# Reordered query stage and context split in a fused attention and expert kernel

**Profiler page.** The page is one execution under the profiler, slowest core; times in us unless marked ns, Lnnn a source line. Parts: engine busy times, 40 slices in busy tenths (PEclk is TensorE's granted clock), DMA queues, the critical chain, the costliest instruction groups (busy, mean ns, idle before and its releaser), DMA issues. The chain is left out here.

```text
span 2534.3 us, 52392 instructions
## 1 busy us (share of the span) xinstructions
PE 2305.5 (91%) x18157; PEld 2086.0 (82%) x18157; DVE 1626.9 (64%) x3971; ACT 1169.8 (46%) x2328; POOL 1191.3 (47%) x1176
## 2 busy tenths in 40 slices
PE   3699999997269995999999999679999999999999
PEld 2488888886269994888888888679999999999998
DVE  5467666666468874777777776665555555555555
ACT  2355555554157773555655655323333333333332
POOL 4345454443510005888888877533343433333343
PEclk9799999997589998999999999689999999999999
DMA  4555555542256653333333332000000000000001
GB/s 135 133 116 124 115 116 122 116 104 103 92 184 224 236 180 110 83 81 80 84 82 78 85 78 61 10 19 20 12 19 12 19 12 12 19 12 19 12 12 52
DMA packets 140220, 201.84 MB, mean 80 GB/s; under 512 B 43851, under 2 KB 121363, under 8 KB 134419
## 3 DMA queue, kind: packets, MB, share of 16 engines
q1 hardware_dynamic: 120530, 163.72, 24.0%
q0 software_dynamic: 19520, 35.91, 5.3%
HBM read 106.49 MB, written 23.59 MB: 51 GB/s over the span
## 5 line engine op out<-in xcount | busy, mean ns | idle before, releaser
L2031 POOL TENSOR_TENSOR e_hid_s<-e_hid,e_hid_s 128x512 fp32r<-128x512 f32 (+1 forms) x231 | 271.3, 1174 | 548.4 <-ACT e_hid_s L2090 548.4
L2059 DVE TENSOR_TENSOR e_hid<-e_sg,e_ps_u 128x512 f32<-128x512 f32 (+1 forms) x231 | 145.6, 630 | 379.7 <-ACT e_sg L2083 320.7
L884 POOL TENSOR_SCALAR a_prob<-a_prob,a_row_inv 100x361 f32<-100x361 f32 x256 | 305.7, 1196 | 105.4 <-DVE a_row_inv L933 97.6
L2043 DVE SCALAR_TENSOR_TENSOR all_acc<-e_ps_d,e_wt,all_acc 128x256 f32<-128x256 f32 x825 | 343.1, 476 | 1.2 <-PE e_ps_d L61 1.1
L353 DVE TENSOR_REDUCE a_neg_max<-a_ps_e 100x1 f32<-100x361 f32 x512 | 248.9, 527 | 131.0 <-PE a_ps_e L566 126.8
L2090 ACT CAST e_hid_s<-e_hid 128x512 fp32r<-128x512 f32 (+1 forms) x231 | 132.9, 575 | 339.0 <-DVE e_hid L2059 225.1
L61 PE MATMUL a_ps_x<-a_ctx_s,a_wk_s 128*128 128x362 f32 x1152 | 242.3, 347 | 26.2 <-DMA all_lower<-in_lower 18.7
L2083 ACT ACTIVATE e_sg<-e_ps_g 128x512 f32<-128x512 f32 (+1 forms) x231 | 127.7, 553 | 241.4 <-PE e_ps_g L61 241.4
L61 PEld LDWEIGHTS a_ps_x<-a_ctx_s,a_wk_s 128*128 128x128 f32 x1152 | 196.2, 196 | 36.5 <-issue 20.4
L925 DVE TENSOR_REDUCE a_neg_max<-a_ps_s 100x1 f32<-100x361 f32 x256 | 135.6, 530 | 140.4 <-PE a_ps_s L1119 137.6
L61 PE MATMUL a_ps_x<-a_wv_s,a_ctx_s 128*128 128x512 f32 (+3 forms) x960 | 215.5, 360 | 4.2 <-DVE a_kl L986 1.3
(11 more groups left out here) (229 smaller groups left out, 5001.2 us busy)
## 6 DMA issues: line engine op xcount, KB each, us to landing
w_w<-in_w SPq DMA_DIRECT2D x40, 1024.0 KB, 6.6
a_ks<-a_kl SPq DMA_DIRECT2D x256, 90.5 KB, 2.1
a_ks<-a_kt_s SPq DMA_DIRECT2D x256, 90.2 KB, 2.9
a_ctx<-in_ctx POOLq DMA_DIRECT2D x32, 361.0 KB, 4.4
a_ks<-a_kt_s POOLq DMA_DIRECT2D x128, 90.2 KB, 3.1
a_ctx<-in_ctx SPq DMA_DIRECT2D x32, 361.0 KB, 3.4
a_qs<-q_parts SPq DMA_DIRECT2D x96, 100.0 KB, 5.0
fe_w<-in_we SPq DMA_DIRECT2D x17, 384.0 KB, 3.1
```

The source lines that it names most:

```text
L884: nc.gpsimd.tensor_scalar(prob[n % 6][:, 0:NK], prob[n % 6][:, 0:NK], row_inv[:, b % 2, h:h + 1], None, ALU.mult).then_inc(n_ready, 1)
L2031: nc.gpsimd.tensor_tensor(hid_s[q][1][:, 0:cols], hid[q][:, 0:cols], hid_s[q][0][:, 0:cols].bitcast(F32), ALU.subtract).then_inc(hid_low, 1)
L2043: nc.vector.scalar_tensor_tensor(acc[:, t, :], ps_d[k][:, 0:D], wt[p][:, t:t + 1], acc[:, t, :], ALU.mult, ALU.add).then_inc(acc_ready, 1)
L2059: nc.vector.tensor_tensor(hid[q][:, 0:cols], sg[q][:, 0:cols], ps_u[q][:, 0:cols], ALU.mult).then_inc(hid_ready, 1)
```

**Old kernel.**

| what | value |
|---|---|
| time, three runs | 2532.78, 2543.42, 2547.05 us; median 2543.42 us |
| profiled execution | 2536.24 us, span 2534.3 us |
| TensorE busy | 2305.5 us, 91% of the span |
| VectorE, ScalarE, GpSimd busy | 1626.9, 1169.8, 1191.3 us |
| TensorE, 0 to 100 us | 1.83, 3.27, 6.88, 6.32, 3.77, 8.18, 7.76, 5.65, 1.65 us busy in the ten-us stretches from 10 us on |
| TensorE, 200 to 400 and 400 to 600 us | 191.07 and 193.34 us busy |

**Task.**

```python
def _L0_xattn_ref(Q, K, V, Wq, bq, Wk, bk, Wv, bv, Wo, bo):   # 16 heads of 16
    q = _split_heads(Q @ Wq.T + bq)
    k = _split_heads(K @ Wk.T + bk)
    v = _split_heads(V @ Wv.T + bv)
    scores = jnp.einsum('bhqd,bhkd->bhqk', q, k) * scale
    attn = jax.nn.softmax(scores, axis=-1)
    ctx = jnp.einsum('bhqk,bhkd->bhqd', attn, v)
    ...
    return ctx @ Wo.T + bo

def reference(x, ctx_1024, ...):        # x: 32 x 100 x 256, ctx_1024: 32 x 361 x 256
    x = x + _L0_xattn_ref(_layernorm(x, axis=-1), ctx_1024, ctx_1024, L0_xattn_Wq, ...)
    x = x + _L0_ffn_ref(_layernorm(x, axis=-1), ...)
    x = x + _L1_xattn_ref(_layernorm(x, axis=-1), ctx_1024, ...)
    x = x + _L1_ffn_ref(_layernorm(x, axis=-1), ...)
    return x
```

**Change tried.** In the query stage VectorE normalises two groups before the first projection and then always two groups ahead, into eight buffers that lie in the (still unused) probability tiles; the next statistics are taken after every other group. The scaling of `bq` moves behind the first normalisations. The K stacks are filled with zeros and ones by ScalarE (three copies of 128x3072, three of 2x2888) and no longer by GpSimd. The first batch's K, and the product of `bv` with `wo`, are computed inside query group 6, their stack copies are issued there, and the loop begins at iteration -1. In the loop ScalarE makes its half of the context split in step 0 and not 2, and GpSimd its half at the head of the iteration, ahead of `load_max(b, 1)`, with `add_bo` behind the issue of the low K part's copy.

```diff
--- before.py
+++ after.py
@@ -98,7 +98,7 @@
     PARTS_Q = (0, 1, 0)
     QB, XB = 4, 8
     QG, XG = NB // QB, NB // XB
-    PREPARED = {0: (0,), 1: (1,), 3: (2,), 5: (3,)}
+    FIRST_K = 6
 
     with ExitStack() as ctx:
         m = Memory(nc, ctx, "a0")
@@ -131,7 +131,8 @@
-        xn = [m.sb(f"xn{j}", [S, D]) for j in two]
+        xn = [prob_t[j // 2][0:S, j % 2 * D:j % 2 * D + D] for j in range(2 * QB)]
+        fill = m.sb("fill", [P, 2])
@@ -157,7 +158,8 @@
-        CLEARED = 14
+        fill_set, ks_cleared = m.sem("fill_set"), m.sem("ks_cleared")
+        CLEARED, KS_CLEARED = 8, 6
...
@@ -218,6 +221,8 @@
                                  q_s[g % 2][i][:, :, :].bitcast(F32)).then_inc(q_stored[g % 2], 16)
 
             for g in range(QG):
+                if g == FIRST_K:
+                    stack_k_high(0)
                 store_q(g)
                 if g == 4:
                     sp.wait_ge(q_stored[0], 32 * 3)
@@ -225,7 +230,7 @@
             for j in two:
                 sp.wait_ge(q_stored[j], 32 * QG // 2)
 
-            for b in range(-2, NB):
+            for b in range(-1, NB):
                 if b % 2 == 0 and b >= 0 and exists(b + 2):
                     load_q((b + 2) // 2)
                 if exists(b + 2):
@@ -233,23 +238,19 @@
 
         @block.gpsimd
         def _(pool):
+            nc.gpsimd.memset(fill[:, 0:1], 0.0).then_inc(fill_set, 1)
+            nc.gpsimd.memset(fill[:, 1:2], 1.0).then_inc(fill_set, 1)
             for j in two:
                 nc.gpsimd.memset(ctx_t[j][:, :, NK:NKE], 0.0).then_inc(cleared, 1)
-            for j in three:
-                nc.gpsimd.memset(ks[j][:, :, :].bitcast(F32), 0.0).then_inc(cleared, 1)
             for j in two:
                 nc.gpsimd.memset(v[j][:, :, :, :], 0.0).then_inc(cleared, 1)
             for j in two:
                 nc.gpsimd.memset(qs[j][:, :, :].bitcast(F32), 0.0).then_inc(cleared, 1)
-            pool.wait_ge(cleared, 9)
+            pool.wait_ge(cleared, 6)
             load_ctx(pool, 0)
             load_ctx(pool, 1)
             for j in two:
-                pool.wait_ge(cleared, 9 + j)
                 nc.gpsimd.memset(v[j][:, :, :, DK:DK + 1], 1.0).then_inc(cleared, 1)
-            for j in three:
-                pool.wait_ge(cleared, 11 + j)
-                nc.gpsimd.memset(ks[j][96:98, :, 0:NK].bitcast(F32), 1.0).then_inc(cleared, 1)
 
             def split_ctx(b):
                 pool.wait_ge(ctx_high, b + 1)
...
@@ -286,24 +288,21 @@
                 if exists(b + 4) and b + 4 >= 2:
                     pool.wait_ge(ctx_low, b + 3)
                     load_ctx(pool, b + 4)
+                if exists(b + 3):
+                    split_ctx(b + 3)
                 if exists(b):
                     load_max(b, 1)
+                if exists(b + 2):
+                    stack_k_low(b + 2)
                 if exists(b - 1):
                     if b == 1:
                         pool.wait_ge(bo_ready, 1)
                     add_bo(b - 1)
-                if exists(b + 2):
-                    stack_k_low(b + 2)
-                if exists(b + 3):
-                    split_ctx(b + 3)
                 if exists(b + 1):
                     load_max(b + 1, 0)
 
         @block.vector
         def _(dve):
-            dve.wait_ge(wq_loaded, 48)
-            nc.vector.tensor_scalar(bq[:, :], bq[:, :], DK ** -0.5, None, ALU.mult).then_inc(bq_ready, 1)
-
             def prepare(j):
                 of_j = slice(j * XB, (j + 1) * XB)
                 dve.wait_ge(x_loaded[j], 16)
@@ -320,9 +319,9 @@
                 dve.wait_ge(rstd_ready, j + 1)
 
             def normalise(b):
-                if b >= 2:
-                    dve.wait_ge(xt_done, b - 1)
-                nc.vector.tensor_scalar(xn[b % 2][:, :], x[:, b, :], q_mv[:, b, 0:1], q_rstd[:, b:b + 1],
+                if b >= 2 * QB:
+                    dve.wait_ge(xt_done, b - 2 * QB + 1)
+                nc.vector.tensor_scalar(xn[b % (2 * QB)][:, :], x[:, b, :], q_mv[:, b, 0:1], q_rstd[:, b:b + 1],
                                         ALU.subtract, ALU.mult).then_inc(xn_ready, 1)
 
             def q_lower(g):
@@ -332,18 +331,38 @@
                                                    q_s[g % 2][0][:, c, :].bitcast(F32), ALU.add, ALU.subtract
                                                    ).then_inc(q_low, 1)
 
-            for g in range(QG):
-                for j in PREPARED.get(g, ()):
-                    prepare(j)
+            def k_lower(b, c):
+                dve.wait_ge(k_high, 2 * b + c + 1)
+                if b >= 2 and c == 0:
+                    dve.wait_ge(k_low_stacked[(b - 2) % 3], LOW_STACKED * ((b - 2) // 3 + 1))
+                nc.vector.scalar_tensor_tensor(kt[b % 2][1][:, c, :], ps_x[:, 0:NKE], bk[:, c:c + 1],
+                                               kt[b % 2][0][:, c, :].bitcast(F32), ALU.add, ALU.subtract
+                                               ).then_inc(k_low, 1)
+
+            def normalise_group(g):
                 for k in range(QB):
                     normalise(g * QB + k)
-                if g >= 1:
-                    q_lower(g - 1)
-            q_lower(QG - 1)
-            dve.wait_ge(loaded, 16 * 4)
-            nc.vector.tensor_copy(bv_rows[:, :, :], bv[:, :].unsqueeze(2).to_broadcast([P, DC, S])).then_inc(bv_ready, 1)
-            dve.wait_ge(bo_done, 1)
-            nc.vector.tensor_tensor(bo[:, :], ps_x[0:S, 0:D], bo[:, :], ALU.add).then_inc(bo_ready, 1)
+
+            prepare(0)
+            normalise_group(0)
+            normalise_group(1)
+            dve.wait_ge(wq_loaded, 48)
+            nc.vector.tensor_scalar(bq[:, :], bq[:, :], DK ** -0.5, None, ALU.mult).then_inc(bq_ready, 1)
+            for g in range(QG):
+                if g % 2 == 0 and g // 2 + 1 < XG:
+                    prepare(g // 2 + 1)
+                q_lower(g)
+                if g + 2 < QG:
+                    normalise_group(g + 2)
+                if g == FIRST_K - 2:
+                    dve.wait_ge(loaded, 16 * 4)
+                    nc.vector.tensor_copy(bv_rows[:, :, :], bv[:, :].unsqueeze(2).to_broadcast([P, DC, S])
+                                          ).then_inc(bv_ready, 1)
+                if g == FIRST_K - 1:
+                    for c in range(DC):
+                        k_lower(0, c)
+                    dve.wait_ge(bo_done, 1)
+                    nc.vector.tensor_tensor(bo[:, :], ps_v[0:S, 0:D], bo[:, :], ALU.add).then_inc(bo_ready, 1)
 
             def reduce(b, h):
                 n = b * H + h
...
@@ -391,7 +402,7 @@
                 dve.wait_ge(x_ready, b + 1)
                 nc.vector.bn_stats(stats[:, b, :], x[:, b, :])
 
-            for b in range(-2, NB + 2):
+            for b in range(-1, NB + 2):
                 for s in range(PAIRS):
                     if s == 0 and exists(b - 2):
                         add_out(b - 2)
@@ -436,15 +447,37 @@
                     nc.scalar.activation(q_s[g % 2][0][:, c, :], q_bank(g, c), ACT.Identity,
                                          bias=bq[:, c:c + 1]).then_inc(q_high, 1)
 
-            act.wait_ge(bq_ready, 1)
+            def k_upper(b, c):
+                act.wait_ge(k_done, 2 * b + c + 1)
+                if b >= 2 and c == 0:
+                    act.wait_ge(k_high_stacked[(b - 2) % 3], HIGH_STACKED * ((b - 2) // 3 + 1))
+                nc.scalar.activation(kt[b % 2][0][:, c, :], ps_x[:, 0:NKE], ACT.Identity,
+                                     bias=bk[:, c:c + 1]).then_inc(k_high, 1)
+
+            act.wait_ge(fill_set, 2)
+            for j in three:
+                nc.scalar.copy(ks[j][:, :, :], fill[:, 0:1].unsqueeze(2).to_broadcast([P, PAIRS, NKP])
+                               ).then_inc(ks_cleared, 1)
+            deviations(0)
             for g in range(QG):
-                for j in PREPARED.get(g, ()):
-                    deviations(j)
                 for k in range(QB):
                     copy_normed(g * QB + k)
                     if k == 1 and g >= 1:
+                        if g == 1:
+                            act.wait_ge(bq_ready, 1)
                         q_upper(g - 1)
-                if g == 5:
+                    if k == 1 and g == FIRST_K:
+                        act.wait_ge(loaded, 16 * 4)
+                        for c in range(DC):
+                            k_upper(0, c)
+                        split_ctx(1)
+                if g % 2 == 0 and g // 2 + 1 < XG:
+                    deviations(g // 2 + 1)
+                if g < 3:
+                    act.wait_ge(ks_cleared, 3 + g)
+                    nc.scalar.copy(ks[g][96:98, :, 0:NK],
+                                   fill[96:98, 1:2].unsqueeze(2).to_broadcast([2, PAIRS, NK])).then_inc(ks_cleared, 1)
+                if g == 4:
                     act.wait_ge(wk_loaded, 16)
                     nc.scalar.copy(wk_s[0][:, :, :], wk_raw[:, :, :]).then_inc(w_high, 1)
                     act.wait_ge(cleared, CLEARED)
```

(36 more changed lines are left out.)

**After the run.** The kernel now needs 1.2% less time.

The changed kernel took 2510.05 us (four runs, 2506.07 to 2511.59), the kernel before 2543.49 us in the same comparison: a ratio of 0.9882, 95% interval 0.9861 to 0.9903. The gain is best put at 18 to 33 us. The profiled execution took 2510.87 us.

A forecast was written before the change was run, and what follows sets the result against it. Up to 100 us TensorE starved by VectorE and a serial chain, in the loop TensorE itself but for a short maxima wait. Query stage and first K 26 plus loop 14 made 40 us, so 2503 us, range 2486 to 2524.

The forecast's parts named there:

- 16 from the query stage: Query stage: tokens normalised ahead save 23 us; ScalarE's ones and remaining half rate cost some, leaving 16 us.
- 10 from the first K: Between last projection and first maxima product: of 19.1 us, 2.5 stay and 6.5 move into the query stage, gaining 10.
- 14 from the loop: Loop: scores wait 27.4 us for the maxima's copy; earlier splits cut about 1 us per wait, 14 us in all.
- the last q: After the query groups: 2.5 us of the time before the first maxima product stay for it.
- tokens normalised ahead remove both: Query stage: three TensorE idles of about 5.4 us and the half-rate projections after them go, 3 x 7.8 = 23 us.
- The half rate: Query stage: projections after idle waits take 5.36 us against 2.95; part of this stays at the start.
- The fills: ScalarE's stack fills: zeros at the start without other work; ones about 3.2 us each, some 5 us showing.
- The forecast rival: Loop: earlier splits cost each of 32 iterations 1 us or more, about 2545 us; no separate chance given.

**Why the prediction was right on the whole and wrong in two of its terms.**

The forecast was 2503 us for 2543 us, a gain of 40 us as 16 from the query stage, 10 from the first K and 14 from the loop, with a range of 2486 to 2524 us. Measured were 2510.05 us, a ratio of 0.9882 (33 us), and ratios of 0.9924 and 0.9927 (18 us) in two later comparisons. Direction and range held; the sum was too high because two of its terms were. That the time came so near to it is in part luck: at the two later ratios it would be 2524 to 2525 us, at the upper end of the range. Taken apart, the gain is 5 us from the query stage, 12 from the first K and 2 from the loop, which makes the 18 us of the later comparisons and not the 33 us of the first.

**The main cause is the first K inside the query groups.** With the query stage's part alone the kernel took 2529.85 us, with the early K added 2517.75 us on the same chip: 12 us of time, forecast as 10. The mechanism was the forecast one. The first maxima product had waited 8.5 us for the K stack, 19.15 us after the last projection; now it comes 1.5 us after it, and from the query stage alone to the early K it moved from 93.31 to 83.21 us. The costs were near the forecast too: the query stage grew by 5.8 us, forecast 6.5, and 1.5 us stay for the last q, forecast 2.5. With K put back behind the groups, and all else of the change kept, the kernel took 2530.37 us, 0.9985 of before.

**The query stage gave 5 us, not 16** (2534.95 to 2529.85 us; first product 6.8 us sooner). The step that failed is "tokens normalised ahead remove both", the waits of about 5.4 us and the half-rate projections behind them.

Some 4 us came from the start, which the sum did not hold: in the changed kernel the first transpose begins at 13.44 us, not 17.15. VectorE no longer waits for the bias and begins 1.0 us sooner (8.77 us, not 9.73). ScalarE's load of a function table, 1.28 us, stood between the first statistics and their square root at 14.23 us; now it is done at 10.22 us, before the statistics are. Two short VectorE operations in this chain are faster as well (0.17 us in place of 1.01, 0.33 in place of 0.65 for one tile of tokens); why was not tested.

Almost nothing came from the waits: up to the last projection TensorE's add up to 24.8 us before and to 23.9 us with the query stage's part alone. The change deepened the buffers from two tokens' tiles to eight, but left the order on VectorE: the tokens of group g+2 are normalised behind the low part of q of group g, as those of g+1 were behind that of g-1 before. The trace shows it, low part at 31.59 us, tokens at 32.14 us, their transposes at 32.60 us. Besides, ScalarE's square roots, and the filling of a stack with ones, stand ahead of the next group's copies, so TensorE waited 4.35 us for a copy. SyncE's first store of q waits for the last of these fills, ScalarE's next high part of q waits 3.16 us for that store, and VectorE's low part and the tokens come behind it: TensorE waited 4.84 us more. The Trainium skill, page "PSUM — Partial Sum Buffer", section "Engine vs sequencer instructions", says that the queues of ScalarE, VectorE and GpSimd are strictly first in, first out; the trace agrees, the copy at 39.90 us stood behind the square root's wait of 5.05 us and a fill of 2.60 us.

The proof came in two steps. With the square roots alone moved behind two copies of the next group, the first maxima product came 10 to 12 us sooner, but TensorE still waited 4.24 and 5.38 us for tokens. With the tokens also moved ahead of the low part, those waits vanished, the stage with the first K fell from about 69 to 49.7 us, and the time to 2501.02 us beside 2520.60 us of the changed kernel on that chip; 13.3 of these 19.6 us are there when the loop starts. So most of the forecast 16 us was there to be had; the diff left it.

**The half rate** came with the waits, as forecast. After the change the granted clock was 0.97 from 30 to 40 us; 0.54, nearly the lower level of 1.2 GHz, from 40 to 50 us, behind waits of 4.35 and 4.84 us; and 0.95 from 50 to 60 us. Eight projections that began at 46.59 us took 5.08 us, against 2.88 us at the upper level of 2.4 GHz. The Trainium skill, "TensorE: Matmul & The Clock Gate", section "What's actually happening", has the clock halved for an idle array and released by activity; the trace agrees by those numbers.

**The loop's order gave about 2 us, not 14.** On one chip the changed kernel took 2520.60 us and, with only the loop's order put back, 2522.20 us; with K put back the pair with and without the new order took 2530.37 and 2529.85 us. Two steps failed. The first is the size of the wait. The forecast took 14 us off 27.4 us, which is what TensorE's weight loads waited; they run ahead of its products, and the products of the same line waited less, 16.9 us in all:

```profile
PE a_ps_g L556 <- DMA a_qs<-a_mt: 16.9, 17, 3.2
```

After the change the weight loads waited 16.4 us and the products 8.5, so that 8.4 us fell off and not 14. The second is the step from a shorter wait to a shorter loop. In every trace with the new order the maxima products wait on the K stack's copy inside the loop, 1.9, 4.6 and 9.4 us in three traces of the changed kernel; in no trace with the old order do they. On the chip where the order alone was put back, the products waited 5.8 us with the new order and 11.7 us with the old for the maxima, but 4.6 us and nothing for the K stack: 1.3 us are left, and the loop was 1.2 us shorter. Such waits differ from execution to execution, and so did the loop: 482.2, 491.4 and 495.7 us for one and the same kernel, against 491.1 us before. Part of the difference is the slower clock behind a wait, 3.57 us for products that take 2.28 us.

The stack's copies did not get slower, 2.9 us from issue to landing with either order. That the K chain (both halves of K, eight stack copies issued one by one, landing) is nearly as long as an iteration, so that it ends last once the other wait is short, is argued from the timeline; a kernel whose stack is complete sooner was not tried. Nor is it shown why the first comparison gave 33 us and the two others 18. The traces show only where it lies: at the first scores product the changed kernel was 17.7 to 19.2 us ahead of before in all three, and in the first its loop was 9 to 14 us shorter than in the others.

**The fills** were about as forecast: the zeros ran from 2.15 to 10.20 us, before ScalarE had other work, and the ones took 2.60 us each against an estimated 3.2. The forecast rival, a loop slower by 1 us or more in each iteration through the earlier splits, did not come.

**What to carry to other kernels.**

More buffers let a producer run ahead only if its own instruction order does: look where the producer's next tile stands in its queue, and behind which wait. Price a wait by the products and not by the weight loads that run ahead of them: here 16.9 us and not 27.4. When a change makes a wait shorter, look for the chain that ends next: here 5.9 us less waiting for one copy brought 4.6 us of waiting for another, and 1.6 us of time. The one-time latency at the start was the surer gain here: of 10.1 us at the first maxima product, 12 us came out in the whole time.

**What was not expected of the hardware.**

One kernel's loop of 32 iterations differed by 13.5 us between three executions (482.2 to 495.7 us), and that is the whole of the 12.0 us between the times of the first and the slowest of them; one trace is too little to read a change of 10 us in such a loop. Copying a single broadcast value into 2 partitions x 2888 elements took ScalarE 2.60 us, nearly as long as into 128 partitions x 3072 (8.05 us for three): here the elements of a partition set the time, and the number of partitions made no difference.
